# The corner products of a batched triangular solver: summed axis outermost, summed by halving, in an eight-core gated delta attention block

## The chip, the cores and the metric

The program runs on all 8 cores of one Trainium2 chip, one launch. Each core gives the attention and feed-forward output of 512 tokens of one of the 4 sequences; the 512 tokens before them (the prefix) it carries through the state alone. The cores do not talk to each other. The metric is the device time in microseconds of the slowest core, and the median of several executions is compared.

## The reference, cut to what matters

```python
h = layernorm(x) * (1 + ca) + sa
x = x + ga * attn(h)                 # the part below
h = layernorm(x) * (1 + cb) + sb
x = x + gb * ffn(h)                  # silu(gate) * up, 256 -> 1024 -> 256

# attn: 16 key heads, 32 value heads, head size 128, sequence 1024, batch 4
q, k, v = silu(causal_conv1d(h @ W_qkv, width 4))
beta, g = sigmoid(h @ W_b), -exp(A_log) * softplus(h @ W_a + dt_bias)
for t in sequence:                   # per value head, state is 128 x 128
    state = state * exp(g_t)
    delta = beta_t * (v_t - k_t @ state)
    state = state + outer(k_t, delta)
    out_t = q_t @ state
out = (rmsnorm(out) * gamma * sigmoid(z)) @ W_out
```

The scan over the sequence is computed in chunks of 128 tokens. Within a chunk the deltas depend on each other through a unit lower triangular 128x128 matrix, and its inverse is what the solver of this case produces. All arithmetic is in float32.

## The kernel before, in words

**Tiling.** The attention work is split into 32 items: 16 key heads times two halves of 512 tokens (`Item(n)`; `ITEMS` is 32). An item has 4 chunks of 128 tokens and 2 value heads, so 8 "units" (`NU`), each with one 128x128 triangular system. Even items are those of the first half (the prefix), odd ones of the second half (full, they also give outputs).

**The stages of an item.** TensorE projects (line 2231), ScalarE copies and scales into `raw` and `cv` (L831, L835), VectorE runs the convolution taps (`tap`, L1505) and the silu (L1519), TensorE forms k k', VectorE writes the systems `lt` (`systems`, L1547) from the decays `dec` that ScalarE wrote (L843). Then comes the inverse of each unit's system: the 16x16 diagonal blocks of all 8 units are inverted on VectorE by `solve`, and TensorE joins these to blocks of 32, 64 and 128 (L2318, L2329, L2339, L2350, L2363, L2371) with copies on ScalarE and 32x32 transposes on VectorE (L1605, L1618, L1624). Last comes the recurrence over the 4 chunks: k times state (L2381), the right side `rn` (`right_side`, L1633), times the inverse `minv` (L2406), `us_end` on ScalarE (L942), the state's product (L2418) and the state's update on VectorE (`state`, L1647). Outputs go through `ob` (`output`, L1656) and GpSimd (L591, L606) to TensorE (L2305).

**The solver.** `blocks` and `tinv` hold one 16x16 block in each of 64 partitions (8 units times 4 blocks of 32, times the two halves of each). They come and go by DMA: SyncE stores `lt` to DRAM (L363), loads `blocks` (L369), and after the last step of `solve` stores `tinv` (L379) and loads it back in another layout as `t16t` (L385). `solve(v, e)` issues step e of the solver as one VectorE instruction. Every step waits on the semaphore `solve_step` for the step before it. Steps 0 to 12 (`SWEEP` is 13) invert the two 8x8 diagonal corners of each block by elimination, with products and additions of 14 to 32 elements in a partition (L1576, L1584, L1587). Steps 13 to 16 form the 8x8 off-diagonal corner as two matrix products of 8x8 by 8x8 in each partition: a multiplication into a cube of 512 elements (L1589, L1594) and a `tensor_reduce` over its innermost axis of 8 (L1592, L1597), twice.

**Order.** The order on each engine is written out by hand. `head` starts the pipeline, `slot` is one period of two items and is repeated, `tail` drains it. In a VectorE slot two items are in the solver: `f1` in the first half of the slot and `p` in the second, and their steps are threaded among taps, right sides and state updates of other items. An engine's queue is in order, so an instruction that waits holds all that stand behind it.

**Names that the change touches.** `HB` is 8, `SB` 16, `NU * NSB` 64. `SOLVE_OPS` is the number of solver steps for an item, 17 before; SyncE's waits at lines 366 and 375 are multiples of it. `solve_tmp` is the cube (64 partitions of 512 floats), `solve_q` the first product's 64 results.

Of the kernel before, what the change touches and what calls it, by code (L numbers as in the profile page):

```python
# [51 lines left out]
SOLVE_OPS = SWEEP + 4  # L52
# [91 lines left out]
def adaln_block(nc, x, has_prefix, w_qkv, w_ba_in, w_c, conv_in, dt_bias, a_log, gamma, w_gu, w_down, cond, w_mod, out):  # L144
# [13 lines left out]
    with ctx:  # L158
# [155 lines left out]
        def scalar_of(a, which, c, h):  # L314

            return table[:, which, a.half * NC + c, 2 * a.k + h:2 * a.k + h + 1]

# [1078 lines left out]
        def _(dve):  # L1396
# [168 lines left out]
            def solve(v, e):  # L1565
# [7 lines left out]
                cube = solve_tmp[:, :].rearrange("p (c i k) -> p c i k", c=HB, i=HB)  # L1573
                q = solve_q[:, :].rearrange("p (c i) -> p c i", c=HB)
# [13 lines left out]
                elif e == SWEEP:  # L1588
                    step = dve.tensor_tensor(cube, coefs[:, 0:HB, HB:SB].rearrange("p k i -> p i k").unsqueeze(1).to_broadcast([NU * NSB, HB, HB, HB]),  # L1589
                                             inv[:, 0:HB, 0:HB].unsqueeze(2).to_broadcast([NU * NSB, HB, HB, HB]), ALU.mult)  # L1590
                elif e == SWEEP + 1:
                    step = dve.tensor_reduce(out=q, in_=cube, op=ALU.add, axis=mybir.AxisListType.X)  # L1592
                elif e == SWEEP + 2:
                    step = dve.tensor_tensor(cube, inv[:, HB:SB, HB:SB].rearrange("p k i -> p i k").unsqueeze(1).to_broadcast([NU * NSB, HB, HB, HB]),  # L1594
                                             q.unsqueeze(2).to_broadcast([NU * NSB, HB, HB, HB]), ALU.mult)
                else:
                    step = dve.tensor_reduce(out=inv[:, 0:HB, HB:SB], in_=cube, op=ALU.add, axis=mybir.AxisListType.X)  # L1597
# [63 lines left out]
            def slot(p, f, p1, f1, p2, f2, p3, f3, f4):  # L1661
# [77 lines left out]
                if f1 is not None:  # L1739
                    solve(f1, 14)  # L1740
# [4 lines left out]
                if f1 is not None:  # L1745
                    for e in range(15, 17):
                        solve(f1, e)
# [93 lines left out]
                if p is not None:  # L1841
                    for e in range(13, 15):
                        solve(p, e)
# [7 lines left out]
                if p is not None:  # L1851
                    for e in range(15, 17):
                        solve(p, e)

            def tail():
# [35 lines left out]
                solve(i29, 14)  # L1891
# [5 lines left out]
                solve(i29, 15)  # L1897
                rest_scalars(i30)
                solve(i29, 16)
# [50 lines left out]
                solve(i30, 14)  # L1950
                right_side(i28, 3, 1)
                lower64(i29)
                for e in range(15, 17):
# [32 lines left out]
                solve(i31, 14)  # L1986
                output(i29, 1)
                for e in range(15, 17):
# [38 lines left out]
            def head():  # L2027
# [55 lines left out]
                for e in range(13, 16):  # L2083
                    solve(i0, e)
                rest_scalars(i1)
                solve(i0, 16)
# [844 lines left out]
```

## Time and profile before

| | |
|---|---|
| runs of the kernel before | 974.67, 978.03, 1034.11 us |
| median | 978.03 us |
| the profiled execution's own time | 985.99 us |
| its span on the slowest core, 7 | 984.5 us (all cores 978.3 to 984.5) |
| PE busy | 912.0 us, 93% of the span |
| DVE (VectorE) busy | 799.9 us, 81%, 2004 instructions |
| ACT (ScalarE) busy | 762.0 us, 77% |
| POOL (GpSimd) busy | 411.9 us, 42% |

Busy time counts an engine's instructions and not its waits. The share is an average over stages with different limits, so it says which engine is full, not which wait ends last. The profiled execution took 1.5 us more than its span, and 8 us more than the median of the runs.

### The profile page before, as it was taken

The numbers are of one execution on the slowest core, as the hardware profiler recorded it, in microseconds if no ns is written. First come the engines' busy times: TensorE is split into PE (matmuls) and PEld (weight loads), VectorE is DVE, ScalarE is ACT, GpSimd is POOL, SyncE is SP. The second block draws the span as 40 slices with busy tenths as digits, with TensorE's granted clock in tenths as the row PEclk, the third lists the DMA queues.
The fourth block names the chain that finished last, engine by engine and source line by source line (L and its number), as shares of the span: only waits on it lengthen the run. The fifth ranks groups of instructions, "written<-read, shape, count | busy, mean of one in ns | idle before, by whom it ended". The sixth has DMA issues, their size and how long they took to land.

```text
span 984.5 us, 32750 instructions; the slowest of 8 cores (978.3 to 984.5 us)
## 1 busy us (share of the span) xinstructions
PE 912.0 (93%) x10804; PEld 665.0 (68%) x10804; DVE 799.9 (81%) x2004; ACT 762.0 (77%) x2436; POOL 411.9 (42%) x636
## 2 busy tenths in 40 slices
PE   5867999999999999899999999999999999898998
PEld 4634677777677677676766667767677677666677
DVE  4789887878899899798988889989898989784352
ACT  3767878787888888788988888888888898766420
POOL 2131234443453635445454545363544542525400
PEclk9968888888999999999999999999999999999999
DMA  5124231424233242423232322314232322313200
GB/s 166 49 62 115 61 84 43 82 60 87 45 78 74 45 105 43 82 64 87 62 88 45 97 55 60 94 39 109 43 86 65 83 63 42 65 28 105 84 0 22
DMA packets 185173, 68.18 MB, mean 69 GB/s; under 512 B 172816, under 2 KB 173328, under 8 KB 184752
## 3 DMA queue, kind: packets, MB, share of 16 engines
q1 hardware_dynamic: 183712, 65.31, 28.8%
q8 instruction: 89, 1.46, 0.6%
q10 hardware_dynamic: 1296, 0.79, 0.3%
q14 instruction: 76, 0.62, 0.2%
HBM read 54.79 MB, written 7.08 MB: 63 GB/s over the span
## 4 chain that ended last, share of the span: by engine, by line
PE 52%; ACT 24%; issue 11%; DVE 6%; DMA 3%; POOL 1%; SPq 1%; ACTq 1%; DVEq 0%; POOLq 0%
PE pb L2231 9%; PE x_ L2406 5%; PE x_ L2381 5%; PE y L2305 4%; ACT cv_th L835 3%; PE x_ L2418 3%; ACT dec L843 3%; PE v_ L2289 3%; PE pb L2277 2%; PE pb L2254 2%; ACT raw L831 2%; ACT tmpq L932 2%; PE j_ L2318 2%; PE j_ L2329 2%; ACT t_q L912 2%
## 5 line engine op out<-in xcount | busy, mean ns | idle before, releaser
L1505 DVE SCALAR_TENSOR_TENSOR cv_th<-raw,conv_par,cv_th 128x512 f32<-128x512 f32 x336 | 252.3, 757 | 34.2 <-ACT cv_th L835 24.4
L2231 PE MATMUL pb<-ht,wa 128*128 128x512 f32 (+1 forms) x512 | 247.5, 587 | 4.0 <-ACT vs L881 2.8
L2231 PEld LDWEIGHTS pb<-ht,wa 128*128 128x128 f32 x512 | 92.1, 202 | 41.6 <-issue 34.4
L942 ACT ACTIVATE us_end<-x_,sca 128x128 f32<-128x128 f32 x224 | 70.9, 372 | 44.9 <-PE x_ L2406 44.4
L591 POOL TENSOR_TENSOR gt<-ob,sg 128x256 f32<-128x256 f32 x64 | 54.7, 855 | 97.9 <-PE v_ L2300 95.6
L831 ACT ACTIVATE raw<-pb 128x512 f32<-128x512 f32 x112 | 66.5, 593 | 33.7 <-PE pb L2231 33.0
L835 ACT ACTIVATE cv_th<-pb,conv_par 128x512 f32<-128x512 f32 x112 | 88.0, 785 | 2.0 <-PE pb L2231 1.2
L843 ACT ACTIVATE dec<-gm,table 128x128 f32<-128x128 f32 x256 | 87.1, 405 | 3.0 <-DVE lt L1547 1.8
L597 POOL TENSOR_SCALAR ssq<-ssq 128x2 f32<-128x2 f32 x64 | 24.5, 384 | 147.8 <-ACT squares_o L954 146.7
L2381 PE MATMUL x_<-states,kt 128*128 128x256 f32 x224 | 74.4, 415 | 11.5 <-ACT minv L917 7.5
L1647 DVE SCALAR_TENSOR_TENSOR states<-states,table,x_ 128x128 f32<-128x128 f32 x192 | 57.8, 342 | 32.1 <-PE x_ L2418 30.2
L1633 DVE SCALAR_TENSOR_TENSOR rn<-x_,table,vs 128x128 f32<-128x128 f32 x224 | 69.7, 340 | 16.1 <-PE x_ L2381 14.1
L2406 PEld LDWEIGHTS x_<-rn,minv 128*128 128x128 f32 x448 | 63.8, 196 | 25.9 <-DVE rn L1633 15.7
L881 ACT ACTIVATE vs<-pb,sca 128x128 f32<-128x128 f32 x256 | 73.5, 404 | 8.2 <-PE pb L2277 8.2
L2406 PE MATMUL x_<-rn,minv 128*128 128x128 f32 x448 | 74.3, 290 | 2.5 <-DVE rn L1633 1.1
L2418 PE MATMUL x_<-us_end,ktok 128*128 128x256 f32 x224 | 72.8, 408 | 1.8 <-ACT us_end L942 1.2
L847 ACT ACTIVATE cv_th<-cv_th 128x512 f32<-128x512 f32 x112 | 71.7, 640 | 1.1 <-DVE cv_th L1505 0.9
L2305 PE MATMUL y<-wc,got 128*128 128x256 f32 x256 | 70.0, 397 | 1.2 <-ACT got L960 1.2
L599 POOL TENSOR_TENSOR rr<-ssq,minus_half 128x2 f32<-128x2 f32 x64 | 67.6, 1056 | 5.3
L2289 PE MATMUL v_<-wc,ht 128*128 128x256 f32 x256 | 69.6, 396 | 0.0
L606 POOL TENSOR_SCALAR gt<-gt,rr 128x128 f32<-128x128 f32 x128 | 65.6, 522 | 8.1 <-POOL gt L591 7.3
L1547 DVE SCALAR_TENSOR_TENSOR lt<-kkm,nrk,dec 128x256 f32<-128x256 f32 x128 | 62.1, 496 | 0.1
(201 smaller groups left out, 2094.1 us busy)
## 6 DMA issues: line engine op xcount, KB each, us to landing
wa<-w_qkv SPq DMA_DIRECT2D x32, 512.0 KB, 5.3
gm<-g_scratch SPq DMA_DIRECT2D x32, 512.0 KB, 4.5
wc<-w_c SPq DMA_DIRECT2D x16, 512.0 KB, 4.2
l_scratch<-lt SPq DMA_DIRECT2D x128, 32.0 KB, 1.7
t16t<-t_scratch SPq DMA_DIRECT2D x32, 128.0 KB, 2.5
minv<-turned SPq DMA_DIRECT2D x128, 32.0 KB, 2.0
blocks<-l_scratch SPq DMA_DIRECT2D x64, 32.0 KB, 2.3
t_scratch<-tinv SPq DMA_DIRECT2D x64, 32.0 KB, 2.3
```

What stands on the lines that cost most here:

```text
L831: act.activation(raw[:, i, TAIL:TAIL + TOK], PB[i % 2][:, :], ACT.Copy)._wait_ge(*ready).then_inc(S["raw_in"], 1)
L835: act.activation(cv[:, i, :], PB[i % 2][:, :], ACT.Identity, bias=conv_par[:, a.k, i, 4:5], scale=conv_par[:, a.k, i, 0:1])._wait_ge(S["pr ...
L843: act.activation(dec[:, u, :], gm[:, u, :], ACT.Exp, bias=scalar_of(a, LOG_COL, c, h))._wait_ge(S["rows_masked"], a.n + 1).then_inc(S["d_r ...
L847: act.activation(th[:, i, :], cv[:, i, :], ACT.Tanh, scale=0.5)._wait_ge(S["conv_tap"], a.tap(i, 3)).then_inc(S["th_ready"], 1)
L881: act.activation(vs[r][:, unit(h, c), :], PB[h][:, c * P:(c + 1) * P], ACT.Copy, scale=sca[r][:, NK + c:NK + c + 1])._wait_ge(S["v_tr"], n ...
L1505: dve.scalar_tensor_tensor(out=cv[:, i, :], in0=raw[:, i, TAIL - j:TAIL - j + TOK], scalar=conv_par[:, a.k, i, j:j + 1], in1=cv[:, i, :], ...
L2231: last = mm(PB[i % 2][:, 0:tokens.stop - tokens.start], wa[a.p][:, k, i * P:(i + 1) * P], ht[a.half][:, k, tokens], start=(k == 0), stop=( ...
L2289: last = mm(V[:, j % 2 * 2 * P:(j % 2 + 1) * 2 * P], ht[1][:, k, j * C:(j + 1) * C], wz[c.w][:, k, :], start=(k == 0), stop=(k == KD - 1))
L2305: last = mm(Y[j // 2][:, j % 2 * D:(j % 2 + 1) * D], got[:, h, :], wo[c.w][:, h, :], start=False, stop=False, skip_group_check=True)._wait ...
L2381: ks = mm(X[:, 0:2 * P], kt[c.r][:, j * C:(j + 1) * C], states[:, c.k, :], start=True, stop=True)
L2406: last = mm(X[:, (2 + h) * P:(3 + h) * P], minv[c.p][:, unit(h, j), :], right, start=True, stop=True)._wait_ge(*ready)
L2418: mm(X[:, 0:2 * P], ktok[c.r][:, j, :], us_end[:, :, :].rearrange("p h i -> p (h i)"), start=True, stop=True)._wait_ge(*ready).then_inc(S[ ...
```

## The change

The steps 0 to 12 of the solver stay. Each of the two corner products was a multiplication and a reduction, and becomes four instructions: one multiplication, laid out so that the summed axis k is the outermost of the cube `[k][c][i]`, and three additions that fold the cube: 256 elements onto 256 (in place), 128 onto 128 (in place), and 64 onto 64, which writes `solve_q` or the corner of `tinv`. In the multiplication before, one operand walked a 16-wide matrix down its columns (innermost step 16 floats) and the other repeated rows of 8. Now one operand is read in rows of 8, repeated, and the other has one element repeated 8 times (innermost step 0) before the next. `SOLVE_OPS` is 21 instead of 17, and the hand-written order puts the added steps directly behind those that they belong to. No other instruction changes.

The diff, with the hunks of `tail` that follow the same pattern left out:

```diff
@@ -49,7 +49,7 @@
 NSB = C // SB
 HB = SB // 2
 SWEEP = 2 * (HB - 1) - 1
-SOLVE_OPS = SWEEP + 4
+SOLVE_OPS = SWEEP + 8
 EPS_NORM = 1e-6
 EPS_LN = 1e-5
 GATE_MIN = 0.25
@@ -314,6 +314,23 @@
         def scalar_of(a, which, c, h):
 
             return table[:, which, a.half * NC + c, 2 * a.k + h:2 * a.k + h + 1]
+
+        def corner_step(eng, v, step, cubes):
+
+            coefs = blocks[v.p][:, :].rearrange("p (j i) -> p j i", i=SB)
+            inv = tinv[v.p][:, :].rearrange("p (c i) -> p c i", i=SB)
+            q = solve_q[:, :].rearrange("p (c i) -> p c i", c=HB)
+            cube = cubes[:, :].rearrange("p (k c i) -> p k c i", k=HB, c=HB)
+            product, level = divmod(step, 4)
+            if level == 0:
+                left, right = ((inv[:, 0:HB, 0:HB], coefs[:, 0:HB, HB:SB]), (q, inv[:, HB:SB, HB:SB]))[product]
+                return eng.tensor_tensor(cube, left.rearrange("p c k -> p k c").unsqueeze(3).to_broadcast([NU * NSB, HB, HB, HB]),
+                                         right.unsqueeze(2).to_broadcast([NU * NSB, HB, HB, HB]), ALU.mult)
+            if level < 3:
+                half = HB >> level
+                low, high = (cubes[:, i * half * HB * HB:(i + 1) * half * HB * HB] for i in range(2))
+                return eng.tensor_tensor(low, low, high, ALU.add)
+            return eng.tensor_tensor((q, inv[:, 0:HB, HB:SB])[product], cube[:, 0, :, :], cube[:, 1, :, :], ALU.add)
 
         block = ctx.enter_context(nc.Block())
 
@@ -1570,8 +1587,6 @@
                     dve.wait_ge(S["tb_init"], v.n + 1)
                 coefs = blocks[v.p][:, :].rearrange("p (j i) -> p j i", i=SB)
                 inv = tinv[v.p][:, :].rearrange("p (c i) -> p c i", i=SB)
-                cube = solve_tmp[:, :].rearrange("p (c i k) -> p c i k", c=HB, i=HB)
-                q = solve_q[:, :].rearrange("p (c i) -> p c i", c=HB)
                 if e == 0:
                     step = dve.tensor_copy(corners(inv)[:, :, 0, 1:HB], corners(coefs)[:, :, 0, 1:HB])
                 elif e < SWEEP:
@@ -1585,16 +1600,8 @@
                     else:
                         rest = corners(inv)[:, :, 0:cols, j + 1:HB]
                         step = dve.tensor_tensor(rest, rest, prod, ALU.add)
-                elif e == SWEEP:
-                    step = dve.tensor_tensor(cube, coefs[:, 0:HB, HB:SB].rearrange("p k i -> p i k").unsqueeze(1).to_broadcast([NU * NSB, HB, HB, HB]),
-                                             inv[:, 0:HB, 0:HB].unsqueeze(2).to_broadcast([NU * NSB, HB, HB, HB]), ALU.mult)
-                elif e == SWEEP + 1:
-                    step = dve.tensor_reduce(out=q, in_=cube, op=ALU.add, axis=mybir.AxisListType.X)
-                elif e == SWEEP + 2:
-                    step = dve.tensor_tensor(cube, inv[:, HB:SB, HB:SB].rearrange("p k i -> p i k").unsqueeze(1).to_broadcast([NU * NSB, HB, HB, HB]),
-                                             q.unsqueeze(2).to_broadcast([NU * NSB, HB, HB, HB]), ALU.mult)
                 else:
-                    step = dve.tensor_reduce(out=inv[:, 0:HB, HB:SB], in_=cube, op=ALU.add, axis=mybir.AxisListType.X)
+                    step = corner_step(dve, v, e - SWEEP, solve_tmp)
                 if base + e > 0:
                     step._wait_ge(S["solve_step"], base + e)
                 step.then_inc(S["solve_step"], 1)
@@ -1737,13 +1744,14 @@
                 if p is not None:
                     systems(p, 1)
                 if f1 is not None:
-                    solve(f1, 14)
+                    for e in range(14, 17):
+                        solve(f1, e)
                 if p is not None:
                     for e in range(2, 4):
                         systems(p, e)
                     rest_scalars(p)
                 if f1 is not None:
-                    for e in range(15, 17):
+                    for e in range(17, 21):
                         solve(f1, e)
                 if f is not None:
                     tap(f, 0)
@@ -1839,7 +1847,7 @@
                 if p1 is not None:
                     state(p1, 2)
                 if p is not None:
-                    for e in range(13, 15):
+                    for e in range(13, 17):
                         solve(p, e)
                 if p1 is not None:
                     for e in range(0, 2):
@@ -1849,7 +1857,7 @@
                 if f1 is not None:
                     lower64(f1)
                 if p is not None:
-                    for e in range(15, 17):
+                    for e in range(17, 21):
                         solve(p, e)
 
             def tail():
...
@@ -2080,10 +2092,11 @@
                 solve(i0, 12)
                 systems(i1, 2)
                 systems(i1, 3)
-                for e in range(13, 16):
+                for e in range(13, 18):
                     solve(i0, e)
                 rest_scalars(i1)
-                solve(i0, 16)
+                for e in range(18, 21):
+                    solve(i0, e)
 
             head()
             slots(slot, 1)
```

## Rows read from the trace of the kernel before

**Rows 1.** The page, part 1: busy time by engine.
```profile
PE 912.0 (93%) x10804; PEld 665.0 (68%) x10804; DVE 799.9 (81%) x2004; ACT 762.0 (77%) x2436; POOL 411.9 (42%) x636
```

**Rows 2.** The page, part 4: the chain that ended last, by engine.
```profile
PE 52%; ACT 24%; issue 11%; DVE 6%; DMA 3%; POOL 1%; SPq 1%; ACTq 1%; DVEq 0%; POOLq 0%
```

**Rows 3.** Waits of TensorE from 200 to 850 us: total, times, longest.
```profile
PE x_ L2406 <- ACT minv L917: 9.3, 12, 0.8
...
PE x_ L2381 <- DVE states L1647: 1.8, 7, 0.5
...
PE x_ L2406 <- DVE rn L1633: 0.3, 1, 0.3
```

**Rows 4.** VectorE's groups by form: count, busy, mean ns, idle before.
```profile
L1589 DVE TENSOR_TENSOR solve_tmp<-blocks,tinv 64x512 f32<-64x512 f32 x32 | 34.6, 1081 | 0.0
L1594 DVE TENSOR_TENSOR solve_tmp<-tinv,solve_q 64x512 f32<-64x512 f32 x32 | 32.9, 1028 | 0.5
```

**Rows 5.** The four corner lines: duration min/median/max in ns.
```profile
L1589 DVE TENSOR_TENSOR solve_tmp<-blocks,tinv x32: 962/1014/1474, 66.3 to 884.1; 64x512 f32<-64x512 f32 x32
L1592 DVE TENSOR_REDUCE solve_q<-solve_tmp x32: 666/672/679, 67.3 to 885.6; 64x64 f32<-64x512 f32 x32
L1594 DVE TENSOR_TENSOR solve_tmp<-tinv,solve_q x32: 998/1014/1229, 68.1 to 886.6; 64x512 f32<-64x512 f32 x32
L1597 DVE TENSOR_REDUCE tinv<-solve_tmp x32: 677/678/679, 69.1 to 887.6; 64x64 f32<-64x512 f32 x32
```

**Rows 6.** The lines with unit-step operands of 512 elements: min/median/max.
```profile
L2097 DVE TENSOR_TENSOR dec<-pt x2: 691/691/691, 932.4 to 937.0; 128x512 f32<-128x512 f32 x2
L2097 DVE TENSOR_TENSOR pt<-pt,dec x2: 691/691/691, 974.4 to 981.3; 128x512 f32<-128x512 f32 x2
```

**Rows 7.** Single sweep steps of item 0, with their duration in ns.
```profile
L1584 DVE TENSOR_TENSOR solve_tmp<-blocks,tinv x1: 176/176/176, 61.3 to 61.3; 64x24 f32<-64x24 f32 x1
L1587 DVE TENSOR_TENSOR tinv<-tinv,solve_tmp x1: 175/175/175, 61.5 to 61.5; 64x24 f32<-64x24 f32 x1
L1587 DVE TENSOR_TENSOR tinv<-tinv,solve_tmp x1: 169/169/169, 64.6 to 64.6; 64x14 f32<-64x14 f32 x1
```

**Rows 8.** Timeline of VectorE in item 0's sweep: start us, duration us.
```profile
61.30 0.18 DVE L1584 TENSOR_TENSOR solve_tmp<-blocks,tinv 64x24 f32<-64x24 f32 x1
61.52 0.17 DVE L1587 TENSOR_TENSOR tinv<-tinv,solve_tmp 64x24 f32<-64x24 f32 x1
61.73 0.18 DVE L1584 TENSOR_TENSOR solve_tmp<-blocks,tinv 64x30 f32<-64x30 f32 x1
```

**Rows 9.** Timeline of VectorE, the corner steps of an item in a slot.
```profile
229.90 0.68 DVE L1592 TENSOR_REDUCE solve_q<-solve_tmp 64x64 f32<-64x512 f32 x1
230.50 0.59 DVE L1633 SCALAR_TENSOR_TENSOR rn<-x_,table,vs 128x128 f32<-128x128 f32 x2
```

**Rows 10.** Timeline, GpSimd and VectorE side by side from 247.9 us.
```profile
247.93 0.62 POOL L584 TENSOR_SCALAR sg<-sg 128x512 f32<-128x512 f32 x1
247.96 0.61 DVE L1584 TENSOR_TENSOR solve_tmp<-blocks,tinv 64x24 f32<-64x24 f32 x1
248.51 1.09 POOL L543 TENSOR_SCALAR_AFFINE_SELECT gm<-gm 128x1024 f32<-128x1024 f32 x1
...
248.61 1.02 DVE L1587 TENSOR_TENSOR tinv<-tinv,solve_tmp 64x24 f32<-64x24 f32 x1
```

**Rows 11.** SyncE's DMA issues around one item's hand-over to the solver.
```profile
256.12 1.81 SPq L363 DMA_DIRECT2D l_scratch<-lt  x4
259.30 0.83 SPq L369 DMA_DIRECT2D blocks<-l_scratch  x2
```

**Rows 12.** The first solver step of the item that follows, VectorE.
```profile
265.99 0.16 DVE L1576 COPY tinv<-blocks 64x14 f32<-64x14 f32 x1
```

**Rows 13.** VectorE's waits for the returned inverse, over the whole span.
```profile
L1605 DVE STREAM_TRANSPOSE t<-t16t 128x256 f32<-128x256 f32 x32 | 13.8, 433 | 2.0 <-DMA t16t<-t_scratch 2.0
```

More of the change, by code:

```diff
@@ L1890, in tail @@
                 systems(i30, 0)
-                solve(i29, 14)
+                for e in range(14, 17):
+                    solve(i29, e)
                 right_side(i27, 2, 0)
@@ L1896, in tail @@
                     systems(i30, e)
-                solve(i29, 15)
+                solve(i29, 17)
                 rest_scalars(i30)
-                solve(i29, 16)
+                for e in range(18, 21):
+                    solve(i29, e)
                 systems(i30, 3)
@@ L1949, in tail @@
                 right_side(i28, 3, 0)
-                solve(i30, 14)
+                for e in range(14, 17):
+                    solve(i30, e)
                 right_side(i28, 3, 1)
                 lower64(i29)
-                for e in range(15, 17):
+                for e in range(17, 21):
                     solve(i30, e)
@@ L1985, in tail @@
                     right_side(i29, 2, e)
-                solve(i31, 14)
+                for e in range(14, 17):
+                    solve(i31, e)
                 output(i29, 1)
-                for e in range(15, 17):
+                for e in range(17, 21):
                     solve(i31, e)
@@ L2082, in head @@
                 systems(i1, 3)
-                for e in range(13, 16):
+                for e in range(13, 18):
                     solve(i0, e)
                 rest_scalars(i1)
-                solve(i0, 16)
+                for e in range(18, 21):
+                    solve(i0, e)
             head()
```

## The prediction

> **What bounds the kernel now.** I read the busy shares first. TensorE is busy for 93% of the span, VectorE for 81%, ScalarE for 77% [rows 1]. The chain that ended last says the same from the other side: 52% of the span lies on TensorE, 24% on ScalarE and only 6% on VectorE [rows 2]. Then I read whom TensorE waits for in the steady part. From 200 to 850 us its waits that end on VectorE come to about 2 us (1.8 on the state update, 0.3 on the right side), the largest one is for ScalarE with 9.3 us [rows 3]. So the reader is to see two things: the engine on which this change works is well filled but is not the one that sets the end, and what VectorE saves or loses in the solver reaches the span only in part. The two bounds for that part are 6%, VectorE's share of the chain, and 81%, its busy share: were it the engine that decides wherever it is busy, each microsecond there would count so often. The rows on TensorE's waits lie close to the low end.
>
> **The corner steps now.** One item pays 1014 + 672 + 1014 + 678 = 3378 ns in medians [rows 5], 32 times, in all 108 us of VectorE. The multiplications are dear: 1014 ns for 512 elements, where an addition of 512 elements with unit steps in all operands takes 691 ns [rows 6]. The difference of 323 ns is 0.63 ns for each element. One operand of the dear form steps by 16 floats from element to element, and nothing else in it is unusual, so I put the difference down to that step.
>
> **Level 0, the new multiplication.** No operand has the step of 16 any more. The result is contiguous, one operand has runs of 8, and the other repeats one element 8 times (innermost step 0). The trace has no large instruction of that kind, so it is bounded: 691 ns, if a repeated element is as good as a run, and 1014 ns, if it is as bad as the step of 16. The nearest rows are the sweep's own multiplications, which read their second operand with innermost step 0: 24 elements in 176 ns, and the addition behind it, with unit steps, 24 elements in 175 ns [rows 7]. At 0.63 ns for each element the multiplication would be 15 ns longer than the addition; it is 1 ns longer. What speaks against trusting this: the addition of 14 elements that lie 16 floats apart takes 169 ns [rows 7], 6 ns less than one of 24, so at this size a bad step doesn't show plainly either. I take 691.
>
> Two rules of the Trainium skill stand on the two sides of this. The cachelines note in "SBUF — State Buffer" (in the section "Door 1: The DMA port swizzle") has successive accesses to one 16-byte line at full rate, with two hits in a line enough; by that an element read 8 times is free and the sum stays as it is. "Vector Engine (DVE) Microarchitecture Reference", section 5.2, wants runs of at least two adjacent words, and a repeated word is not an adjacent one; its 1.73 ns per column for one bad source would be an estimate of 1.73 x 512, 886 ns, plus the fixed part. Taken to the letter the second rule leaves level 0 where it was, and that is the first rival below.
>
> **The additions.** They are 256, 128 and 64 elements with unit steps (the last one of the second product writes rows of 8). A line through 24 elements in 175 ns and 512 in 691 [rows 6, 7] has a slope of 1.057 ns: 256 give 420, 128 give 285, 64 give 217, in sum 922 ns. They replace a reduction of 672 or 678. A product is then 691 + 922 = 1613, two are 3226 ns, against 3378: 152 ns less of pure duration.
>
> **The waits between them.** Each added step waits for the one right ahead of it. A dependent step starts about 0.04 us after the end of the other (61.30 + 0.18 = 61.48, the next starts at 61.52; 61.52 + 0.17 = 61.69, the next at 61.73) [rows 8]. A step that doesn't need the result starts before the end: 229.90 + 0.68 = 230.58, the next one at 230.50 [rows 9]. The number of neighbours without a dependency stays the same, since the added steps all stand behind their own; four dependent neighbours more in each item cost 4 x 0.04 = 0.16 us. That eats the 0.152: an item comes out at +0.01 us, 32 items at +0.3 us. The conversion from two instructions to four is a draw.
>
> **What waits behind.** In the first half of a slot level 0 stands ahead of four other items' steps and is 0.32 us shorter; the steps 14 to 16 then stand ahead of the last two systems and take 0.42 + 0.285 + 0.217 + 0.08 - 0.08 = 0.92 us where the reduction took 0.60 to the next start [rows 9]. The last systems are written as late as before. Their store is issued by SyncE at 256.12, the blocks are fetched at 259.30 [rows 11] and the solver first reads them at 265.99 [rows 12], so some tenths of a microsecond would be covered anyway; if that cover were gone, they would count in full, 0.3 us for each item or 10 us. SyncE's queue gets no instruction more, its two waits on the step count only get another constant. In the other direction, the returned inverse makes VectorE wait 2.0 us in all 32 items [rows 13], so a later store of `tinv` by a few hundredths has room too. In the second half the product of steps 13 to 16 stands ahead of the right side of the recurrence: 1.613 + 0.12 against 1.686 + 0.04, 0.01 us later.
>
> **GpSimd.** A short VectorE step with two operands in SBUF took 0.61 us instead of 0.17 beside GpSimd's line 584, and the next 1.02 us beside line 543, ending in both cases as GpSimd's instruction does [rows 10]. The reductions, with one operand, never show this: their longest is 679 ns [rows 5]. The multiplications do: their means are 1081 and 1028 against medians of 1014 [rows 4, 5], together 81 ns an item on 2.03 us of exposed work. The additions bring 1.84 us of exposed work where there was none: +74 ns at the same rate, and the shorter multiplications give back a third, -26. That is +0.05 us an item, +1.5 us in all. The Trainium skill ("SBUF — State Buffer", section "Terms") calls the pair of ports that the two engines share exclusive for a full instruction, the loser being blocked. The trace agrees with that, and the rule speaks against the change.
>
> **Sum.** VectorE gets 0.3 + 1.5 = 1.8 us more work. Of this 6% to 81% reach the end: 0.1 to 1.5 us, and near the low end of that by TensorE's waits; I take 0.5. The profiled execution of 985.99 us would be 986.5, and the median of the runs shown, 8 us below it, 978.5. That is no change: about 2% (20 us) is what a measurement of this kernel can tell from nothing.
>
> **Rivals.**
> First, a repeated element is not a run, and level 0 stays at 1014 ns; then the change doesn't do what it says. For: it is the only operand form that the trace doesn't price at this size. Against: the 1 ns at 24 elements. Then 2 x 323 ns an item, 20.7 us, come on top: VectorE gets 22.5 us more, 1.4 to 18.2 of them reach the end, and with the share of a third (VectorE 81% full leaves little room in slots) the median is 986.
> Second, the other side, slower by over 2%: GpSimd's lock catches one addition of every item in full. Its price is 1.02 - 0.17 = 0.85 us an item [rows 10], 27 us on VectorE, and at 81% 22 us: 1000 us. It decides from about 28 caught items of 32 on. Against it stands that mean and median of the multiplications differ by only 14 and 67 ns.
> Third, a little faster: inside the slots the fixed part of short steps may be smaller than in item 0's run, and 20 to 30 ns on each of six additions are 0.15 us an item, 5 us of VectorE, of which at most 4 reach the end: 974. For faster by over 2% there is no mechanism: all the change can save on VectorE is some 5 us.
>
> **How the numbers follow.** The forecast has 0.73, the first rival 0.13, the third 0.10, the second 0.02, and 0.02 is left for what I don't see. The forecast's own range is 975 to 982, from the spread of the lower runs (974.67 to 978.03) and its terms. The range 971 to 989 takes in the third rival and most of the first; its end at 996, and the second, are left out. Faster by over 2% 0.01, within 94 in 100, slower by over 2% 0.05 (the end of the first rival, the second).
>
> **What would show it.** Level 0 right: its median near 691 ns, wrong: near 1014. Additions right: 420, 285 and 217 ns, each within 20, and starts 0.04 us behind the end of the one before. GpSimd right: the additions' means some 10 to 20 ns over their medians, VectorE's busy time near 796 us (799.9 [rows 1], less 152 ns x 32 or 4.9 us, and 1.5 us more from GpSimd), and TensorE's busy time unchanged. The prediction would be wrong if VectorE's work falls or grows by over 10 us, or if the median moves by more than 10 us with VectorE's work unchanged; the latter would mean that the order of the slots reacts to shifts of tenths of a microsecond.

## The result

The changed kernel took 984.39 us in the median of 18 runs (980.31 the lowest), the kernel before 976.42 us in 18 runs. The ratio is 1.0068, with a 95% interval of 1.0043 to 1.0092: slower by two thirds of a percent, some 6.6 us. A second comparison on another chip (e9, 12 runs against 35 of before) gave 1.0054 (1.0020 to 1.0088). The ratios are of undisturbed runs, so the first is a little smaller than that of the two medians (1.0082). The prediction was 978.5 us, within 2% of before, with a range of 971 to 989. The measured time lies in that range and within 2% of before, but not in the forecast's own range of 975 to 982, and the kernel is slower beyond its interval where the forecast had half a microsecond.

Busy time by engine of the changed kernel, from the page, then its chain that ended last by engine. They answer to [rows 1] and [rows 2]:

```profile
PE 899.1 (91%) x10804; PEld 656.5 (67%) x10804; DVE 816.3 (83%) x2132; ACT 760.7 (77%) x2436; POOL 401.9 (41%) x636
...
PE 51%; ACT 16%; issue 13%; DVE 9%; POOL 5%; DMA 4%; SPq 1%; ACTq 0%; DVEq 0%; POOLq 0%
```

VectorE is busy for 816.3 us, 16.4 more than before, and that is the number that the prediction missed: it had 796. GpSimd's share of the chain rose from 1% to 5%, VectorE's from 6% to 9%, and ScalarE's fell from 24% to 16%. (The two figures of TensorE's busy time can't be compared: in the profile of before the clock was granted at 0.950 on the core shown, here at 0.969.)

The lines of the corner products, grouped by form (count, busy us, mean ns, idle before). L327 is the multiplication, L332 the two in-place additions, L333 the last one, L1549 a product of 8 elements that other items' scalars need. They answer to [rows 4]:

```profile
L332 DVE TENSOR_TENSOR solve_tmp<-solve_tmp 64x256 f32<-64x256 f32 x64 | 33.7, 526 | 1.6
L327 DVE TENSOR_TENSOR solve_tmp<-tinv,blocks 64x512 f32<-64x512 f32 x32 | 25.8, 805 | 0.0
L327 DVE TENSOR_TENSOR solve_tmp<-solve_q,tinv 64x512 f32<-64x512 f32 x32 | 21.9, 684 | 0.5
L332 DVE TENSOR_TENSOR solve_tmp<-solve_tmp 64x128 f32<-64x128 f32 x64 | 21.1, 330 | 2.2
L1549 DVE TENSOR_TENSOR sca<-nrk,table 128x8 f32<-128x8 f32 x32 | 12.5, 392 | 0.0
L333 DVE TENSOR_TENSOR tinv<-solve_tmp 64x64 f32<-64x64 f32 x32 | 7.6, 238 | 1.1
L333 DVE TENSOR_TENSOR solve_q<-solve_tmp 64x64 f32<-64x64 f32 x32 | 7.0, 219 | 1.1
```

And the spread of the multiplication and of single additions of the changed kernel, min/median/max in ns. They answer to [rows 5]:

```profile
L327 DVE TENSOR_TENSOR solve_tmp<-tinv,blocks x32: 639/677/1415, 71.4 to 879.1; 64x512 f32<-64x512 f32 x32
L327 DVE TENSOR_TENSOR solve_tmp<-solve_q,tinv x32: 672/682/781, 73.1 to 882.1; 64x512 f32<-64x512 f32 x32
...
L332 DVE TENSOR_TENSOR solve_tmp<-solve_tmp x1: 419/419/419, 223.7 to 223.7; 64x256 f32<-64x256 f32 x1
...
L332 DVE TENSOR_TENSOR solve_tmp<-solve_tmp x1: 986/986/986, 226.6 to 226.6; 64x256 f32<-64x256 f32 x1
```

The reader is to see that undisturbed every piece costs what it was forecast to cost: 677 and 682 ns for 691, 419 for 420. The means are what differs: 805 for the first multiplication, 526 for the addition of 256. Of two additions of one item, 2.8 us apart, one takes 419 ns and the other 986. The timelines of VectorE and of GpSimd for these microseconds, one below the other (start us, duration us):

```profile
223.04 0.67 DVE L327 TENSOR_TENSOR solve_tmp<-tinv,blocks 64x512 f32<-64x512 f32 x1
223.75 0.74 DVE L332 TENSOR_TENSOR solve_tmp<-solve_tmp 64x256 f32<-64x256 f32 x2
224.52 0.22 DVE L333 TENSOR_TENSOR solve_q<-solve_tmp 64x64 f32<-64x64 f32 x1
...
225.86 0.68 DVE L327 TENSOR_TENSOR solve_tmp<-solve_q,tinv 64x512 f32<-64x512 f32 x1
226.57 1.39 DVE L332 TENSOR_TENSOR solve_tmp<-solve_tmp 64x256 f32<-64x256 f32 x2
228.00 0.27 DVE L333 TENSOR_TENSOR tinv<-solve_tmp 64x64 f32<-64x64 f32 x1
```

```profile
223.15 1.13 POOL L616 TENSOR_TENSOR rr<-ssq,minus_half 128x2 f32<-128x2 f32 x1
...
226.56 0.72 POOL L608 TENSOR_TENSOR gt<-ob,sg 128x256 f32<-128x256 f32 x1
227.46 0.75 POOL L623 TENSOR_SCALAR gt<-gt,rr 128x128 f32<-128x128 f32 x2 [0.18 <-POOL gt L608]
```

GpSimd's output gate (L608) starts 0.01 us ahead of the addition, and the pair of additions takes 1.39 us instead of 0.74. The order of every engine is fixed, so the same two instructions meet in slot after slot: the pairs at 173.69, 226.57, 280.49 and 332.94 us all show 1.39 us, and each of the twelve at this place between 173 and 760 us takes 1.19 to 1.65. In the kernel before, the same gate (231.36 to 232.09 us) met the multiplication that started at 231.67; that one took 1.23 us instead of 1.01. But it did so in two slots only (at 172.75 and 231.67 us). In the slots from 286 to 712 us the gate starts 1.1 us behind that multiplication, beside the reduction, which GpSimd doesn't hold up: its longest is 679 ns.

What that does further down is in the waits of TensorE from 200 to 850 us (total, times, longest), which answer to [rows 3]:

```profile
PE x_ L2394 <- POOL states L595: 12.0, 11, 1.4
PE x_ L2419 <- ACT minv L934: 9.2, 12, 0.9
```

L595 is GpSimd's mask of the state, between the prefix item of a key head and the full one. It stands on the recurrence. The wait for it is new, but not all of it is added time. In the kernel before, TensorE waited at the same place for ScalarE:

```profile
PE x_ L2381 <- ACT minv L917: 6.4, 10, 0.6
```

With the 1.8 us on the state update [rows 3] that is 8.2 us before. In the changed kernel this entry is gone, and the place has 12.0 us and 0.4 on the state update. The net is 4.2 us more. In the kernel before (first fence) the mask ran in a gap of VectorE's; in the changed kernel (second fence) VectorE comes about half a microsecond later, its next tap needn't wait for ScalarE any more, and the mask, 0.48 us of work, takes 1.50:

```profile
235.98 0.60 DVE L1647 SCALAR_TENSOR_TENSOR states<-states,table,x_ 128x128 f32<-128x128 f32 x2
236.67 0.48 POOL L578 TENSOR_SCALAR states<-states,prefix_flag 128x256 f32<-128x256 f32 x1 [3.22 <-DVE states L1647]
237.13 0.90 DVE L1505 SCALAR_TENSOR_TENSOR cv_th<-raw,conv_par,cv_th 128x512 f32<-128x512 f32 x1 [0.56 <-ACT raw L831]
```

```profile
230.42 0.60 DVE L1654 SCALAR_TENSOR_TENSOR states<-states,table,x_ 128x128 f32<-128x128 f32 x2
230.94 0.75 DVE L1522 SCALAR_TENSOR_TENSOR cv_th<-raw,conv_par,cv_th 128x512 f32<-128x512 f32 x1
231.12 1.50 POOL L595 TENSOR_SCALAR states<-states,prefix_flag 128x256 f32<-128x256 f32 x1 [2.91 <-DVE states L1654]
```

So the theory after the result was: VectorE's additions and GpSimd's large instructions block each other; this makes VectorE late, and the lateness costs through the blocked mask. The rivals were the longer chain of dependent steps with its changed order, and plain load on VectorE.

### The profile page after: what moved, and what is told of

Read it like the earlier page. It is cut to its first block, busy times and chain, and to the rows that moved or that the text cites. A ratio compares the mean times of both kernels' runs of the same rounds, so it can differ in the third digit from the quotient of the medians.

```text
span 983.5 us, 32878 instructions; the slowest of 8 cores (971.0 to 983.5 us)
## 1 busy us (share of the span) xinstructions
PE 899.1 (91%) x10804; PEld 656.5 (67%) x10804; DVE 816.3 (83%) x2132; ACT 760.7 (77%) x2436; POOL 401.9 (41%) x636
## 4 chain that ended last, share of the span: by engine, by line
PE 51%; ACT 16%; issue 13%; DVE 9%; POOL 5%; DMA 4%; SPq 1%; ACTq 0%; DVEq 0%; POOLq 0%
PE pb L2244 7%; PE v_ L2302 5%; PE x_ L2419 5%; PE x_ L2394 4%; PE y L2318 4%; PE x_ L2431 3%; PE pb L2290 3%; PE pb L2267 2%; ACT dec L860 2%; ACT cv_th L852 2%; PE j_ L2342 2%; PE j_ L2331 2%; POOL states L595 2%; PE pb L2838 2%; PE q_ L2439 2%
## 5 line engine op out<-in xcount | busy, mean ns | idle before, releaser
L1522 DVE SCALAR_TENSOR_TENSOR cv_th<-raw,conv_par,cv_th 128x512 f32<-128x512 f32 x336 | 250.0, 752 | 20.8 <-ACT cv_th L852 17.2
L2244 PE MATMUL pb<-ht,wa 128*128 128x512 f32 (+1 forms) x512 | 244.5, 581 | 3.7 <-ACT vs L898 2.6
L608 POOL TENSOR_TENSOR gt<-ob,sg 128x256 f32<-128x256 f32 x64 | 51.0, 798 | 98.3 <-PE v_ L2313 96.0
L2394 PE MATMUL x_<-states,kt 128*128 128x256 f32 x224 | 72.2, 404 | 17.8 <-POOL states L595 13.1
L2419 PEld LDWEIGHTS x_<-rn,minv 128*128 128x128 f32 x448 | 62.2, 192 | 27.0 <-DVE rn L1640 18.3
L2431 PE MATMUL x_<-us_end,ktok 128*128 128x256 f32 x224 | 70.8, 398 | 1.5 <-ACT us_end L959 0.9
L2302 PE MATMUL v_<-wc,ht 128*128 128x256 f32 x256 | 67.0, 385 | 0.0
L616 POOL TENSOR_TENSOR rr<-ssq,minus_half 128x2 f32<-128x2 f32 x64 | 60.1, 940 | 5.3
```

Source lines behind the costliest of these rows:

```text
L1522: dve.scalar_tensor_tensor(out=cv[:, i, :], in0=raw[:, i, TAIL - j:TAIL - j + TOK], scalar=conv_par[:, a.k, i, j:j + 1], in1=cv[:, i, :], ...
L2244: last = mm(PB[i % 2][:, 0:tokens.stop - tokens.start], wa[a.p][:, k, i * P:(i + 1) * P], ht[a.half][:, k, tokens], start=(k == 0), stop=( ...
L2302: last = mm(V[:, j % 2 * 2 * P:(j % 2 + 1) * 2 * P], ht[1][:, k, j * C:(j + 1) * C], wz[c.w][:, k, :], start=(k == 0), stop=(k == KD - 1))
L2394: ks = mm(X[:, 0:2 * P], kt[c.r][:, j * C:(j + 1) * C], states[:, c.k, :], start=True, stop=True)
L2419: last = mm(X[:, (2 + h) * P:(3 + h) * P], minv[c.p][:, unit(h, j), :], right, start=True, stop=True)._wait_ge(*ready)
L2431: mm(X[:, 0:2 * P], ktok[c.r][:, j, :], us_end[:, :, :].rearrange("p h i -> p (h i)"), start=True, stop=True)._wait_ge(*ready).then_inc(S[ ...
```

## The experiments

Each of the twelve kernels was timed in 5 rounds. Where the runs' median moved with the clock that a core was granted, I also compare single cores: those of all runs that were granted a clock from 0.980 to just under 0.988, the median of their spans, with a 95% interval from resampling whole runs. The entries of e2, e5 and e7 rest on few such cores (8, 11 and 3). The ratio is of runs, to the runs of before on the same chip.

| run | ratio to before | 95% interval | cores at equal clock, us over before |
|---|---|---|---|
| e1 level 0 only | 0.9986 | 0.9954 to 1.0018 | -2.3 (-3.6 to -0.2) |
| e2 halving only | 1.0191 | 1.0156 to 1.0226 | +17.1 (15.5 to 19.8) |
| e3 before, made late | 1.0031 | 1.0003 to 1.0059 | +3.4 (2.0 to 5.0) |
| e4 changed, mask on VectorE | 1.0019 | 0.9984 to 1.0053 | +1.5 (0.1 to 3.2) |
| e5 changed, gate early | none, too few runs (6) | | +6.1 (3.5 to 9.7) |
| e6 before, mask on VectorE | 1.0008 | 0.9962 to 1.0055 | +2.3 (-2.8 to 4.8) |
| e7 halving only, mask on VectorE | 1.0147 | 1.0092 to 1.0203 | +17.2 (14.6 to 22.8) |
| e8 changed, both mends | 1.0048 | 0.9997 to 1.0100 | +3.1 (0.5 to 6.4) |
| e9 changed, again | 1.0054 | 1.0020 to 1.0088 | +4.6 (3.3 to 5.4) |
| e10 before, GpSimd small | 0.9961 | 0.9917 to 1.0004 | -4.4 (-5.9 to -2.5) |
| e11 changed, GpSimd small | 0.9976 | 0.9938 to 1.0015 | -5.5 (-7.2 to -3.8) |
| e12 changed, gate early, again | 1.0049 | 1.0010 to 1.0088 | +3.5 (2.0 to 5.1) |

**Half the change: the new multiplication alone (e1).**

```diff
-cube = solve_tmp[:, :].rearrange("p (c i k) -> p c i k", c=HB, i=HB)
+cube = solve_tmp[:, :].rearrange("p (k c i) -> p k c i", k=HB, c=HB)
 # products as in the changed kernel, then
-step = dve.tensor_reduce(out=q, in_=cube, ...)
+step = dve.tensor_reduce(out=q, in_=cube.rearrange("p k c i -> p c i k"), ...)
```

> The new multiplication (level 0, summed axis outermost) alone; the sum stays one tensor_reduce, which now reads the cube with a step of 64 floats. 17 steps, order of before. Theory (GpSimd and VectorE block each other on two-operand work; the additions are what is exposed): the multiplications take 680 ns, the reductions are not exposed and take 672 ns if their step is free and about 672 + 0.63 x 512 = 995 ns if it is not. In the first case VectorE's busy time falls by some 20 us to 780 us and the kernel is level with before or up to 6 us faster; in the second it stays at 800 us and the kernel is level with before (within 2 us). Rival (the changed order of the slots and the length of the solver's chain, not the blocking, made the changed kernel slower): this one keeps the order of before, so it too is level with before; the two are told apart by the halving kernel of this set.

The corner lines of this kernel, min/median/max in ns:

```profile
L1589 DVE TENSOR_TENSOR solve_tmp<-tinv,blocks x32: 640/676/1304, 69.4 to 875.9; 64x512 f32<-64x512 f32 x32
L1592 DVE TENSOR_REDUCE solve_q<-solve_tmp x32: 1012/1024/1037, 70.2 to 877.3; 64x64 f32<-64x512 f32 x32
...
L1597 DVE TENSOR_REDUCE tinv<-solve_tmp x32: 1014/1048/1066, 71.9 to 879.6; 64x64 f32<-64x512 f32 x32
```

The second case came true. The 0.34 us that a multiplication gains, the reduction loses: 1024 ns at a step of 64 floats against 672 with step 1, 0.69 ns for each element. The bad step has only moved from one instruction to the next. But the reductions stay free of GpSimd (1012 to 1037 ns over 32 of them), and this kernel is not slower than before. VectorE was busy for 803.7 us, 3.8 more than before, and at equal clock the kernel is 2.3 us faster, so VectorE's busy time alone doesn't set the time at this scale. It is the best of the kernels that compute everything, though by its ratio not clear of before.

**The other half: the additions alone (e2).**

```diff
-cube = cubes[:, :].rearrange("p (k c i) -> p k c i", k=HB, c=HB)   # and its products
+cube = cubes[:, :].rearrange("p (c i k) -> p c i k", c=HB, i=HB)   # products as before
-low, high = (cubes[:, i * half * HB * HB:(i + 1) * half * HB * HB] for i in range(2))
+low, high = (cube[:, :, :, i * half:(i + 1) * half] for i in range(2))
```

> The multiplication of before (1014 ns, summed axis innermost) with the three additions of the changed kernel, now along the innermost axis (runs of 4, of 2, and single words in the last). 21 steps, order of the changed kernel. Theory: the additions bring the exposure to GpSimd, so VectorE's busy time is that of the changed kernel, 816 us, plus 2 x 0.33 x 32 = 21 us and a little for the last addition, some 838 us, and the kernel is slower than before by 1.0 to 2 per cent (10 to 20 us). Rival (VectorE has room; only the order matters): the same time as the changed kernel, 0.7 per cent over before, in spite of 21 us more on VectorE.

VectorE was busy for 831.5 us (the sum had 838) and the kernel was 1.9% slower, at the upper end of what the theory gave. Against the changed kernel it has 15 us more on VectorE and is 12 to 13 us slower, so over this step most of each microsecond counts (the two kernels were timed on different chips, each against before). The rival by which only the order matters has fallen: the order is the changed kernel's.

**Lateness by itself (e3).**

```diff
     for e in range(15, 17):
         solve(p, e)
+    one = dve.tensor_reduce(out=spare[:, :], in_=gate_b[...], op=ALU.add, ...)   # 512 floats
```

> The kernel before, with one more VectorE instruction in each steady slot, right behind the last solver step of the item that ends there: a reduction of 512 floats that nothing uses, about 0.67 us, one operand, so GpSimd cannot hold it up and it holds nobody up itself. It makes VectorE late at the point where in the changed kernel one addition takes 0.66 us too long. Theory (lateness there closes the gap of 0.56 us in which GpSimd masked the state; the mask is then blocked by the taps, takes 1.5 us instead of 0.48, and TensorE waits 1.1 us for it in each slot): GpSimd's mask shows medians over 1 us, TensorE's wait for it appears with some 10 us, and the kernel is 3 to 8 us slower than before. Rival (diffuse load on VectorE at the conversion of 16.4 us more work to 6.6 us): 15 x 0.67 = 10 us more work cost 4 us, without a wait of TensorE for the mask. Rival (nothing of this decides): level with before within 1.5 us.

Its mask of the state, min/median/max in ns, and in a fence of its own TensorE's wait for it (total, times, longest, 200 to 850 us):

```profile
L579 POOL TENSOR_SCALAR states<-states,prefix_flag x16: 481/1506/1552, 126.2 to 904.4; 128x256 f32<-128x256 f32 x16
```

```profile
PE x_ L2386 <- POOL states L579: 10.8, 11, 1.0
```

One idle reduction of 0.67 us in each of 14 slots brings up the wait that the changed kernel has, 1.5 us for the mask, and costs 3.0 us. That shows how the wait comes about: by VectorE's lateness at the end of the slot, whatever its cause. It doesn't show what the wait is worth, since 10 us more load stands beside it.

**The wait for the mask taken away, in two ways (e4, e5, e12), with a control (e6) and both (e8).**

```diff
 # state(c, j), VectorE: e4, e6, e7, e8
+if j == NC - 1 and not c.full:
+    dve.tensor_scalar(states[:, c.k, :], states[:, c.k, :], prefix_flag[:, 0:1], 1.0, ALU.mult, ALU.mult)
 # mask_state(c), GpSimd: the same instruction taken out
```

```diff
 # GpSimd's slot: e5, e8, e12
     norm(f4, 3)
+    gated(f4, 3)
     query_scalars(f2)
-    gated(f4, 3)
     scaled(f4, 3)
```

> The changed kernel, with the mask of the state moved from GpSimd to VectorE, right behind the state's last update, 16 times 0.3 us. Theory (TensorE's new wait of 12 us for the blocked mask is most of what the change costs): that wait is gone, VectorE has 4 to 5 us more to do, and the kernel is 3 to 6 us faster than the changed one, about level with before. Rival (diffuse load on VectorE): 5 us more work on VectorE make it 0 to 2 us slower than the changed kernel.

> The changed kernel, with one GpSimd instruction of the slot moved: the output gate of the last chunk (128x256, 0.72 us) now stands ahead of GpSimd's query scalars (three small instructions, some 2 us) and no longer starts in the moment in which the first addition of the second product starts. VectorE's order is untouched. Theory (that collision makes VectorE 0.66 us late in each slot, the lateness closes the gap in which GpSimd masks the state, and TensorE waits): the first addition takes 0.42 us again, VectorE's busy time falls by some 9 us (15 slots x 0.6), the mask takes 0.48 us, TensorE's wait for it is gone and the kernel is 4 to 6 us faster than the changed one, level with before. Rival (the changed kernel's time is that of the longer chain of dependent steps and the changed order on VectorE): no change, still 0.7 per cent over before.

> The kernel before with the mask of the state on VectorE (16 x 0.3 us). It is the control of the changed kernel with the same edit, which came out 0.5 per cent under the changed kernel. Theory (the edit helps there because it removes a wait that the change brought): here there is no such wait, TensorE's time stays, VectorE has 5 us more work, and the result is level with before or 0 to 3 us slower. Rival (the edit is good for both kernels, so it says nothing of the change): 3 to 6 us faster than before.

> The changed kernel with both mends: the output gate moved ahead and the mask of the state on VectorE. Theory: each mend removes the same wait, so together they give what one gives, level with before, within 2 us of either; VectorE has 9 us less of waiting inside its additions and 5 us more of work. Rival (two separate costs): the gains add, and the kernel is 3 to 6 us faster than before.

> The changed kernel with GpSimd's last output gate ahead of its query scalars, a second time, since the first set gave it no interval. In that profile the 256-element additions had a mean of 458 ns (526 in the changed kernel) and TensorE's wait for the mask was 1.3 us (12.0), and at equal clock its cores were 4.7 us over before. Theory (the wait for the mask is 4 to 5 of the 6.6 us): 2 to 3 us over before. Rival (the wait for the mask is cover for other waits that take its place): 4 to 6 us over before, within 2 us of the changed kernel beside it.

With the mask on VectorE the wait was gone and the kernel stood at 1.0019; the control, the same edit in the kernel before, stood at 1.0008. That fits the theory, though TensorE now waits 8.0 us at that place for ScalarE's `minv`. The other way doesn't. With the gate moved ahead, the additions of 256 came to a mean of 451 ns and TensorE's wait for the mask fell from 12.2 to 1.4 us (e12; the changed kernel beside it is e9), and yet the ratio fell only from 1.0054 to 1.0049; at equal clock the two are 1.1 us apart (-1.9 to +0.5). (The expectation of e12 puts e5 at 4.7 us over before at equal clock; by the window of the table it is 6.1.) What took its place is in the groups of e12 by form and, below them, in its waits of TensorE: the last addition of the first product (361 ns for 219) now meets GpSimd, L1549 still does, and TensorE waits again for ScalarE's `minv`, as before the change, and for VectorE's right side.

```profile
L327 DVE TENSOR_TENSOR solve_tmp<-tinv,blocks 64x512 f32<-64x512 f32 x32 | 25.4, 795 | 0.0
...
L1549 DVE TENSOR_TENSOR sca<-nrk,table 128x8 f32<-128x8 f32 x32 | 12.9, 404 | 0.0
L333 DVE TENSOR_TENSOR solve_q<-solve_tmp 64x64 f32<-64x64 f32 x32 | 11.6, 361 | 1.1
```

```profile
PE x_ L2394 <- ACT minv L934: 6.3, 10, 0.6
PE x_ L2419 <- DVE rn L1640: 2.4, 11, 0.7
PE x_ L2394 <- POOL states L595: 1.4, 1, 1.4
```

VectorE is still busy for 811.0 us; moving one partner away won 4 us of 16. With both mends (e8) the ratio is 1.0048, no better than either, so the gains don't add; but its expectation, level with before, isn't shown either, as the interval runs from 0 to 10 us over. The wait for the mask is real, but that it is most of the cost has not been shown: one mend says 3 us of 5, the other 1. The first also takes 16 large instructions off GpSimd, which may be what tells them apart; I didn't try that by itself.

**Load with the wait taken away (e7).**

> The multiplication of before with the additions of the changed kernel, and the mask of the state on VectorE. Without the mask's move it was 1.9 per cent over before (18.7 us), with TensorE waiting 15.7 us for GpSimd's mask. If that wait is most of it, as in the changed kernel, this is 5 to 7 us faster, 1.3 per cent over before. If VectorE's 31 us more of work than in the kernel before are what costs by now, it is within 3 us of the kernel without the mask's move.

The ratio came to 1.0147 after 1.0191, with intervals that overlap. At equal clock the kernel with the old multiplication and the additions has +17.1 us without the mask's move and +17.2 with it, from few cores (8 and 3; at 0.972 to 0.980 it is +18.3 from 41 cores and +16.8 from 5). At the place of the mask's wait (15.7 us in e2) TensorE now waited 11.8 us for ScalarE's `minv`, where the kernel before has 6.4. By the ratios the gain is 4.3 us, between the two expectations; by the few cores at equal clock it is about nothing. Either way most of the 17 to 19 us stays when the mask's wait is gone. That it is VectorE's load (31 to 33 us more than before) fits, but isn't separated from the conflicts.

**The conflicts taken away (e10, e11).**

```diff
 # GpSimd, in both kernels; the rest of each result is left uncomputed
-pool.tensor_scalar(states[:, c.k, :], states[:, c.k, :], ...)      # mask
+pool.tensor_scalar(states[:, c.k, 0:2], states[:, c.k, 0:2], ...)
-two = sg[:, 2 * i:2 * i + 2, :]                                    # gates
+two = sg[:, 2 * i:2 * i + 1, 0:2]
 # gated and scaled likewise on 2 columns of each head
```

> The kernel before, with GpSimd's large work made small: the output gates, their scaling, the gate's affine step and the mask of the state touch only 2 columns (the gates' first item excepted); the rest of their result is left uncomputed. The masking of the decay rows (1.09 us, 32 times) and the copy of the identity stay. Every wait and every semaphore stays. Here it is the reference for its twin with the changed solver. Theory (port conflicts): VectorE's busy time falls by 8 to 10 us to some 790 us, and the kernel is 0 to 4 us faster than before. Rival (conflicts are of no account): level with before.

> The changed kernel with the same small GpSimd work, against its twin. Theory (what the change costs is that additions and the mask of the state block each other with GpSimd's large work): without that work the additions take 0.42 and 0.29 us, VectorE's busy time is within 8 us of the twin's, TensorE has no wait for the mask, and the difference to the twin is 0 to 2 us. Rival (the chain of four more dependent steps and the changed order on VectorE): the difference to the twin stays at 6 to 7 us.

> The changed kernel itself, on the same chip as the three others of this set, so that they have it as a reference beside before. Every theory expects 1.0068 (1.0043 to 1.0092) to before, TensorE's wait for the masked state of 10 to 15 us, and the additions of 256 elements at a mean near 0.53 us.

Busy time of the kernel before with small GpSimd work, then of the changed one:

```profile
PE 887.9 (91%) x10804; PEld 650.0 (67%) x10804; DVE 788.5 (81%) x2004; ACT 759.4 (78%) x2436; POOL 340.3 (35%) x636
```

```profile
PE 889.4 (92%) x10804; PEld 651.9 (67%) x10804; DVE 783.8 (81%) x2132; ACT 758.8 (78%) x2436; POOL 325.8 (34%) x636
```

And the changed kernel's own lines there:

```profile
L332 DVE TENSOR_TENSOR solve_tmp<-solve_tmp 64x256 f32<-64x256 f32 x64 | 27.7, 433 | 1.6
L327 DVE TENSOR_TENSOR solve_tmp<-tinv,blocks 64x512 f32<-64x512 f32 x32 | 22.1, 691 | 0.0
...
L332 DVE TENSOR_TENSOR solve_tmp<-solve_tmp 64x128 f32<-64x128 f32 x64 | 18.1, 283 | 2.2
L333 DVE TENSOR_TENSOR tinv<-solve_tmp 64x64 f32<-64x64 f32 x32 | 6.9, 217 | 1.1
```

This decides between conflicts and order. Without GpSimd's large work the changed solver is 4.7 us cheaper on VectorE (788.5 - 783.8), where with it it is 14.7 to 16.4 us dearer (814.6 and 816.3 against 799.9). Both twins are faster than the kernel before, by 4.4 and 5.5 us at equal clock, and they are level with each other: 0.9961 and 0.9976, at equal clock -1.1 us (-3.1 to +0.8) apart, where the changed kernel beside them stands at +4.6 us (3.3 to 5.4). TensorE waits 7.0 us for ScalarE's `minv` at the place of the mask in both, and for the mask in neither. The four more dependent steps and the changed order of VectorE, which both are still there, add nothing that can be measured, net of what the 4.7 us less on VectorE may give back. Two limits stay. The ratios of the twins alone are too wide to part them from the changed kernel (the intervals of e9 and e11 overlap), so this rests on the cores at equal clock. And it shows that the cost needs GpSimd's large work, not through which conflict it comes: the additions, the other small instructions of VectorE or the mask.

## Why the prediction was right, and where its sizes were wrong

What came true is that the kernel changed by less than 2%, and the prices of the single instructions. By its own sign the prediction failed in one step: it would be wrong if VectorE's work grew by over 10 us, and it grew by 16.4 (14.7 in e9). The range of 971 to 989 had been opened upwards for the first rival, a dear level 0, which did not occur. That the measured time lies in it is in part luck.

**Level 0 at 691 ns: right.** 677 and 682 ns. An element that is read 8 times is as good as a run, and the first rival, by which it is not, has fallen. That the old form's 1014 ns came from the step of 16 floats was an inference; e1 supports it, as the cost reappeared in the instruction that took over the long step. Of the two rules of the Trainium skill that the prediction set against each other, the trace agrees with the one of "SBUF — State Buffer".

**The additions at 420, 285 and 217 ns: right,** as the undisturbed rows (419, and 283 and 217 as means in e11) show. So is "the conversion from two instructions to four is a draw": 152 ns less of duration for each of 32 items is 4.9 us, and e11 against e10 shows 4.7 us, with no loss from the four waits in the time of the twins.

**GpSimd: the mechanism right, its size wrong by a factor of more than ten.** The step reads "that is +0.05 us an item, +1.5 us in all". Measured, the changed kernel's VectorE has 16.4 us more where e10 and e11 have 4.7 less: some 20 us, 0.6 us an item. The groups say where. The corner lines took 110.8 us before and 117.1 after, 6.3 more; in e10 and e11 they took 108.6 and 103.5, 5.1 less. So 11.4 of the 20 us lie on them, most of it on the additions of 256 with (526 - 433) x 64 = 6.0 us and those of 128 with 3.0. The others are small instructions that the change didn't touch and for which the prediction had no term. Of the 16.4 us between the two profiles, 6.3 are the corner lines, 6.7 the product of 8 elements, L1549 (L1532 before), and 7.0 the sweep's steps of 24 and 30 elements (56.5 us for 49.5); the remaining groups together are 3.6 us shorter. Here are the small ones in the kernel before, then in the changed one:

```profile
L1584 DVE TENSOR_TENSOR solve_tmp<-blocks,tinv 64x30 f32<-64x30 f32 x64 | 14.0, 218 | 0.2
L1587 DVE TENSOR_TENSOR tinv<-tinv,solve_tmp 64x30 f32<-64x30 f32 x64 | 12.0, 188 | 0.2
L1587 DVE TENSOR_TENSOR tinv<-tinv,solve_tmp 64x24 f32<-64x24 f32 x64 | 11.8, 185 | 0.6
L1584 DVE TENSOR_TENSOR solve_tmp<-blocks,tinv 64x24 f32<-64x24 f32 x64 | 11.7, 183 | 0.1
L1532 DVE TENSOR_TENSOR sca<-nrk,table 128x8 f32<-128x8 f32 x32 | 5.8, 181 | 0.0
```

```profile
L1599 DVE TENSOR_TENSOR solve_tmp<-blocks,tinv 64x30 f32<-64x30 f32 x64 | 15.5, 243 | 0.2
L1602 DVE TENSOR_TENSOR tinv<-tinv,solve_tmp 64x30 f32<-64x30 f32 x64 | 13.8, 216 | 0.2
L1599 DVE TENSOR_TENSOR solve_tmp<-blocks,tinv 64x24 f32<-64x24 f32 x64 | 13.8, 215 | 0.1
L1602 DVE TENSOR_TENSOR tinv<-tinv,solve_tmp 64x24 f32<-64x24 f32 x64 | 13.4, 210 | 0.6
```

Some of that needs no addition at all: in e1 the product of 8 elements has a mean of 273 ns, 2.9 us more than before.

The prediction took the mean excess of the multiplications as a rate for each microsecond of exposed work, as if the meetings were random. They are not: the order is fixed and periodic, so a pair meets in most slots or in few, and a small instruction that was only shifted in time can be caught as well. The kernel before showed this behind its median: of the first multiplications, nine between 303 and 781 us took 1.24 to 1.47 us, where the median is 1.01. The prediction's second rival had this mechanism at 0.85 us an item, nearer to the 0.6 than the forecast's 0.05; its conversion at 81% was too dear.

**The share that reaches the end: mis-sized.** The prediction took 6% to 81% and went to the low end because TensorE hardly waited for VectorE. 16.4 us became 5.3 to 6.6 us, a third to two fifths; 10 us in e3 became 3.0, three tenths. From there on it climbs: from the changed kernel to e2, 15 us became 12 to 13. The missing waits of TensorE for VectorE were a poor guide, since the new wait arose on GpSimd's mask, which VectorE had made late, and in e7 on ScalarE's `minv`.

**"Some tenths of a microsecond would be covered anyway": right for the solver's data** (VectorE's wait for the returned inverse was 1.6 us, 2.0 before), **but it named the wrong cover.** The cover that went was the gap of 0.56 us in which the mask ran; what that is worth by itself stays open, as said for e12.

## What to carry to other kernels

- Compare instructions by their operand streams too: a reduction with one operand in SBUF didn't meet GpSimd here (666 to 679 ns in 64 of 64), an addition with two did (419 ns alone, 986 beside the gate). In a kernel with GpSimd in use, its price is its duration plus what it meets.
- In a pipeline written out by hand, price conflicts by laying the two timelines of a slot over each other at their shifted times, not by a rate. And test with the suspected partner made small before trusting a mend that moves it.
- When a step of an operand costs, look who reads the array next: changing the layout took 0.34 us from the product, put 0.35 us on the reduction and left the sum where it was.

## What the runs showed of the hardware

- A `tensor_reduce` of 512 floats takes 672 ns at step 1 and 1024 ns at a step of 64 floats; a product of 512 takes 677 ns with one element repeated 8 times and 1014 with a step of 16 floats. Halving over pieces down to single words 8 floats apart costs the last addition 266 to 270 ns instead of 217 (e2).
- Not every GpSimd instruction blocks. The power of 2 columns (L616, 1.13 us, at 223.15) runs beside an addition that takes its 419 ns, while the gate on 256 columns (0.72 us) holds one up for 0.57 us (986 ns for 419).
- The blocking goes both ways: beside VectorE's taps the mask of 0.48 us took 1.50 us.
